# Theta and phi of the image two on moved ahead of the last folded-weight products of a passage, with a phi copy and waits rearranged

## The chip, the cores and the metric

One core of a Trainium2 chip runs the whole program. The metric is device time in microseconds (us); the kernel before has a median of 280.8 us over 3 runs (280.72 to 280.86). The engines are named as in the profile: PE is TensorE, DVE is VectorE, ACT is ScalarE, POOL is GpSimd, and SP is SyncE, which here only issues DMAs.

## The reference, cut to what matters

The input x has 16 images of 256 channels by 32x32 pixels. Per image there is a self-attention whose keys and values are pooled 2x2, then a residual sum, and then a filter over the channels:

```python
theta = einsum('bchw,kc->bkhw', x, theta_w)              # 32 channels, 1024 pixels
phi   = pool2(einsum('bchw,kc->bkhw', x, phi_w))         # 32 channels, 256 pixels
beta  = softmax(einsum('bnk,bkm->bnm', theta, phi))      # 1024 x 256
g     = pool2(einsum('bchw,kc->bkhw', x, g_w))           # 128 channels, 256 pixels
o_in  = einsum('bcm,bnm->bcn', g, beta)                  # 128 x 1024
x     = gamma * einsum('bchw,kc->bkhw', o_in, o_w) + x
out   = x + einsum('fc,bchw->bfhw', tpl, x)              # tpl: a 256x256 circulant, 27 taps wide
```

All of it is fp32. The kernel folds the output projection and the channel filter into one 256x128 weight ("folded weights", w2), so that an image's output is (identity + filter) of x plus w2 times o_in. Each fp32 operand of most products is split into a high and a low part, so a product takes three matmuls: high*high, high*low, low*high.

## The kernel before, in words

An image is numbered n = 2i + par, with i from 0 to 7 and par 0 or 1. Its 1024 pixels are treated in two halves h of 512, its output in two channel tiles f of 128. `over_images` calls `image(i, par)` of each engine: the first pair and the last pair are written out, the six pairs between run in a hardware loop whose body holds two images. I call one `image(i, par)` a passage. In passage n the engines finish image n (probabilities, attention, folded-weight products, output), do the scores of image n + 1, and the theta and phi projection of image n + 2. The order on each engine is the order in which the code is written; semaphores tie the engines together.

The names that matter, with the lines of before:

- `theta_phi` (L1053, matmuls at L1069) writes theta and phi of the image two on into the psum bank psY[:, 1]. That bank also holds o_in of half 1, so it waits for `o_in_lo_ready[1]`.
- ACT copies theta out of that bank as the high part (`theta_high`, L591), copies it once more to further rows of theta_aug (`theta_copy`, L597); DVE takes the low part (`theta_low`, L781), pools phi (`pool_phi`, L774) and takes phi's low part (`split_phi`, L793) after ACT's high part (`phi_high`, L639). `phi_copy` (L644, ACT) puts a second copy of phi's high part on other rows.
- `g_projection` (L1074) and `pool_g` (L800) make g; `g_transposed` (L1098) turns it into the bank psV[:, 0]; `gT_high` (ACT L624) and `gT_low` (DVE L804) split it.
- `scores` (L1113) writes two psum tensors, psX for half 0 and psZ for half 1. DVE takes the row maxima (`maxima`, L839), ACT the exponentials with their sums (`exp_sums`, L604) and the logarithm (`ln_sums`, L610); DVE makes a shift of them and writes it into rows of theta_aug (`shifts`, `turn_shifts`, `spread_shifts`, L844 to L879).
- `scores_transposed` (L1129) then writes the shifted scores, transposed, over psX and psZ; ACT's `probabilities_high` (L620) and `probabilities` (L615) take the exponential twice, POOL's `prob_low` (L486) the low part. The next image's `scores` overwrites psX and psZ, so it waits for `prob_ready`.
- `attention_input_high` and `attention_input_low` (L1184, L1190) make o_in; ACT or DVE split it (`o_in_high`, `o_in_low`); `filter_x` (L1045 to L1047, L1159) adds the channel filter of x; `add_high_attention` (L1204) and `add_low_attention` (L1208) the folded-weight products; `out_of_psum` (ACT L635 for f = 1, DVE L824 for f = 0) writes y, which SP stores.

Theta's high part is the first work of ACT's passage; in passage n it belongs to image n + 1 (`ni, npar`):

```python
if has_next(i, par):
    theta_high(ni, npar, 0)
    theta_high(ni, npar, 1)
probabilities_high(i, par, 0)
```

## Time and profile before

| | before |
|---|---|
| median of the runs | 280.8 us |
| the profiled execution's own time | 281.36 us |
| its span, from first to last instruction | 279.6 us |
| ACT busy | 234.8 us, 84% of the span |
| DVE busy | 219.4 us, 78% |
| POOL busy | 189.3 us, 68% |
| PE's granted clock | 1.0 of full speed (2.4 GHz) in every slice |
| HBM over the span | 122 GB/s |

Busy time is the time an engine spends in instructions that the profile counts. The duration of a matmul row is longer than its distance to the next matmul's start, since matmuls overlap; distances between starts are what a row of matmuls takes.

### The profile page before, as it was taken

Reading aid. Unit: us, or ns where it says so; the run is one execution under the profiler, and the core shown is the slowest. Engines: PE = TensorE matmul, PEld = TensorE weight load, DVE = VectorE, ACT = ScalarE, POOL = GpSimd, SP = SyncE. Lnnn points to the kernel's source line nnn. Section 1 sums busy time; section 2 is a strip of 40 time slices with the busy share of each in tenths; the row PEclk is TensorE's granted clock in tenths of the full one; section 3 lists DMA queues with packets and bytes.
Section 4 is the critical chain, followed back from the end, with each engine's and each line's share of the span. In section 5 each row is a group of like instructions: output and inputs, shape, how many; then the busy total and the mean of one; then the engine's idle time right before and its main releaser. Section 6 shows DMA issues by size and latency. Waiting matters only on the chain.

```text
span 279.6 us, 4395 instructions
## 1 busy us (share of the span) xinstructions
PE 268.3 (96%) x1168; PEld 187.8 (67%) x1168; DVE 219.4 (78%) x396; ACT 234.8 (84%) x531; POOL 189.3 (68%) x119
## 2 busy tenths in 40 slices
PE   7999999999999999999999999999999999999995
PEld 3456677676776767677676667767677676767863
DVE  4877977878778686887968788787877878787873
ACT  4789779797996979799797988979799797979862
POOL 1588987969486785958678497767949677683300
PEclk9999999999999999999999999999999999999999
DMA  7874455262654606355361645526164461406034
GB/s 205 240 207 79 151 179 167 90 155 105 194 154 166 181 32 177 136 186 159 142 146 61 199 142 179 167 112 169 64 196 150 173 173 74 122 0 194 2 154 150
DMA packets 17380, 40.10 MB, mean 143 GB/s; under 512 B 2654, under 2 KB 3578, under 8 KB 17214
## 3 DMA queue, kind: packets, MB, share of 16 engines
q1 hardware_dynamic: 16682, 39.53, 45.9%
q10 hardware_dynamic: 688, 0.46, 0.5%
q8 instruction: 4, 0.07, 0.1%
q14 instruction: 6, 0.05, 0.1%
HBM read 17.45 MB, written 16.78 MB: 122 GB/s over the span
## 4 chain that ended last, share of the span: by engine, by line
PE 56%; ACT 30%; issue 7%; DMA 3%; DVE 1%; POOL 1%; SPq 1%; ACTq 0%; DVEq 0%; POOLq 0%
PE psY L1069 10%; ACT prob_hi L620 9%; ACT prob L615 8%; PE psV L1204 8%; PE psY L1184 6%; ACT theta_aug L591 4%; PE psV L1208 4%; PE psZ L1113 4%; PE psY L1190 3%; ACT theta_aug L597 3%; DMA x_raw<-x 3%; PE psY L1204 2%; PE psV L1047 2%; PE psV L1045 2%; PE psV L1046 2%
## 5 line engine op out<-in xcount | busy, mean ns | idle before, releaser
L486 POOL TENSOR_TENSOR prob_lo<-prob,prob_hi 128x1024 fp32r<-128x1024 f32 x30 | 72.0, 2398 | 53.9 <-ACT prob L615 53.9
L479 POOL TENSOR_TENSOR x_lo<-x_raw,x_hi 128x1024 fp32r<-128x1024 f32 x30 | 71.6, 2387 | 9.8 <-ACT x_hi L586 8.0
L528 POOL TENSOR_TENSOR x_raw<-x_raw 128x512 f32<-128x512 f32 x28 | 36.2, 1292 | 0.0
L586 ACT CAST x_hi<-x_raw 128x1024 fp32r<-128x1024 f32 x30 | 31.1, 1037 | 1.0 <-DMA x_raw<-x 0.6
L813 DVE TENSOR_TENSOR o_in_lo<-psY,o_in_hi 128x512 fp32r<-128x512 f32 x30 | 20.7, 690 | 11.0 <-ACT o_in_hi L628 10.6
L839 DVE TENSOR_REDUCE neg_max<-psX 128x4 f32<-128x1024 f32 x15 | 18.4, 1225 | 13.0 <-PE psX L1113 13.0
L604 ACT ACTIVATE psX<-psX,neg_max 128x256 f32<-128x256 f32 x60 | 27.3, 460 | 1.4 <-DVE neg_max L839 1.4
L604 ACT ACTIVATE psZ<-psZ,neg_max 128x256 f32<-128x256 f32 x60 | 27.9, 494 | 0.0
L624 ACT CAST gT_hi<-psV 128x256 fp32r<-128x256 f32 x15 | 5.6, 373 | 24.4 <-PE psV L1098 24.4
L1184 PE MATMUL psY<-prob_hi,gT_hi 128*128 128x512 f32 x60 | 24.3, 405 | 0.5 <-ACT prob_hi L620 0.4
L1184 PE MATMUL psY<-prob_hi,gT_lo 128*128 128x512 f32 x60 | 23.7, 395 | 0.0
L781 DVE TENSOR_TENSOR theta_aug<-psY,theta_aug 32x512 fp32r<-32x512 f32 x30 | 20.6, 686 | 2.5 <-ACT theta_aug L591 1.7
L774 DVE TENSOR_REDUCE psY<-psY 32x128 f32<-32x512 f32 x30 | 20.9, 696 | 2.1
L635 ACT COPY y<-psV 128x512 f32<-128x512 f32 x30 | 17.8, 594 | 2.0 <-PE psV L1208 2.0
L1190 PE MATMUL psY<-prob_lo,gT_hi 128*128 128x512 f32 x60 | 19.1, 400 | 0.2 <-POOL prob_lo L486 0.2
L597 ACT CAST theta_aug<-theta_aug 32x512 fp32r<-32x512 f32 x30 | 18.5, 619 | 0.7
L591 ACT CAST theta_aug<-psY 32x512 fp32r<-32x512 f32 x30 | 17.3, 576 | 2.1 <-PE psY L1069 0.8
L879 DVE TENSOR_TENSOR theta_aug<-psZ,own_tile 16x512 fp32r<-16x512 f32 x28 | 17.9, 678 | 0.5
L839 DVE TENSOR_REDUCE neg_max<-psZ 128x4 f32<-128x1024 f32 x15 | 18.2, 1215 | 0.0
L620 ACT ACTIVATE prob_hi<-psX 128x1024 fp32r<-128x1024 f32 x16 | 16.4, 1025 | 1.1 <-PE psX L1129 0.7
L1069 PE MATMUL psY<-x_raw,proj_raw 128*64 128x512 f32 x64 | 17.0, 616 | 0.0
L620 ACT ACTIVATE prob_hi<-psZ 128x1024 fp32r<-128x1024 f32 x16 | 16.4, 1028 | 0.5 <-PE psZ L1129 0.2
(231 smaller groups left out, 730.8 us busy)
## 6 DMA issues: line engine op xcount, KB each, us to landing
x_raw<-x SPq DMA_DIRECT2D x30, 512.0 KB, 4.6
out<-y SPq DMA_DIRECT2D x15, 1024.0 KB, 4.1
x_edge<-x_hi SPq DMA_DIRECT2D x56, 52.0 KB
x_edge<-x_lo SPq DMA_DIRECT2D x28, 52.0 KB
x_raw<-x SPq DMA_DIRECT2D x4, 256.0 KB, 4.2
x_edge<-x_hi SPq DMA_DIRECT2D x8, 104.0 KB
out<-y SPq DMA_DIRECT2D x3, 256.0 KB, 2.0
x_edge<-x_lo SPq DMA_DIRECT2D x4, 104.0 KB
```

Of the source, the lines that this page charges most:

```text
L479: nc.gpsimd.tensor_tensor(x_lo[:, par, :, cols], x_raw[:, par, :, cols], x_hi[:, par, :, cols].bitcast(F32), ALU.subtract).then_inc(x_lo_r ...
L486: nc.gpsimd.tensor_tensor(prob_lo[:, h], prob[:, h], prob_hi[:, h].bitcast(F32), ALU.subtract).then_inc(prob_lo_ready, 1)
L528: nc.gpsimd.tensor_tensor(x_raw[:, par, 0, cols], x_raw[:, par, 0, cols], x_raw[:, par, 1, cols], ALU.add).then_inc(x_summed[h], 1)
L586: nc.scalar.copy(x_hi[:, par, :, cols], x_raw[:, par, :, cols]).then_inc(x_hi_ready[h], 1)
L591: nc.scalar.copy(theta_aug[0:K, par, h * HALF:(h + 1) * HALF], thetaphi_rows(h)[0:K, :]).then_inc(theta_hi_ready, 1)
L604: last = nc.scalar.activation(tiles[:, t, :], tiles[:, t, :], ACT.Exp, bias=neg_max[:, col:col + 1], accum_out=exp_sum[:, col:col + 1])
L620: nc.scalar.activation(prob_hi[:, h], scores_ps[h][:, :, :], ACT.Exp).then_inc(prob_hi_ready, 1)
L839: nc.vector.tensor_reduce(neg_max[:, h * NT:(h + 1) * NT], tiles, AXIS.X, ALU.max, negate=True).then_inc(neg_max_ready, 1)
L1069: last = nc.tensor.matmul(thetaphi_rows(h), weights, x_raw[:, par, t, h * HALF:(h + 1) * HALF], start=t == 0, stop=t == CT - 1)
L1184: nc.tensor.matmul(o_in_bank(i, par, h), g_part[:, t, :], prob_hi[:, h, t, :], start=t == 0 and g_part is gT_hi, stop=False)
L1190: last = nc.tensor.matmul(o_in_bank(i, par, h), gT_hi[:, t, :], prob_lo[:, h, t, :], start=False, stop=t == MT - 1)
L1204: nc.tensor.matmul(out_bank(i, par, h, f), w2_part, o_in_hi[:, h, :], start=False, stop=False)
```

## The change

Six edits:

1. PE: `theta_phi` of the image two on and `g_transposed` of the next image stand directly behind the last `filter_x` of a passage, ahead of the four high and two low folded-weight products of half 1. Those six are ordered f = 1 complete, then f = 0.
2. PE: `scores_transposed` of half 1 goes ahead of the first `g_projection`; the second `g_projection` goes ahead of `attention_input_high` of half 0.
3. ACT: `gT_high` and `theta_high` of half 0 stand at the end of a passage, ahead of the last `out_of_psum`; `theta_high` of half 1, both `theta_copy` and then `phi_high` stand between `probabilities` of half 0 and `probabilities_high` of half 1. `phi_high` now waits for `phi_copied`.
4. `phi_copy` goes from ACT (which read SBUF) to DVE (which reads the pooled phi in psum, as `phi_high` does).
5. DVE: `theta_low` of half 1 goes behind the second `pool_g`.
6. PE: semaphore waits that other waits of PE imply are left out, in `theta_phi`, `g_transposed`, `scores`, `filter_x`, `attention_input_high`, `add_high_attention` and `add_low_attention`.

The same reordering is made where the first passage is written out. No product, split or transfer is added or dropped.

On PE, the end of a passage in the loop, before: the filter of half 1 with f = 1 (L1045 to L1159), the six folded-weight products (L1204, L1208), theta and phi (L1069), the transposes of g (L1098).

```order
L1045 MATMUL psV<-x_hi,band_mix_hi 128x512
L1046 MATMUL psV<-x_lo,band_mix_hi 128x512
L1047 MATMUL psV<-x_hi,band_mix_lo 128x512
L1159 MATMUL psV<-x_edge,edge_w 128x512
L1204 MATMUL psV<-o_in_hi,w_hi 128x512
L1204 MATMUL psV<-o_in_hi,w_lo 128x512
L1204 MATMUL psY<-o_in_hi,w_sum_hi 128x512
L1204 MATMUL psY<-o_in_hi,w_sum_lo 128x512
L1208 MATMUL psV<-o_in_lo,w_hi 128x512
L1208 MATMUL psY<-o_in_lo,w_sum_hi 128x512
L1069 MATMUL psY<-x_raw,proj_raw 64x512 x2
L1069 MATMUL psY<-x_raw,proj_diff 64x512 x2
```

The same place of the changed kernel, whose lines are 5 to 14 further down (theta and phi L1074, transposes L1104, folded-weight products L1217 and L1222):

```order
L1050 MATMUL psV<-x_hi,band_mix_hi 128x512
L1051 MATMUL psV<-x_lo,band_mix_hi 128x512
L1052 MATMUL psV<-x_hi,band_mix_lo 128x512
L1170 MATMUL psV<-x_edge,edge_w 128x512
L1074 MATMUL psY<-x_raw,proj_raw 64x512 x2
L1074 MATMUL psY<-x_raw,proj_diff 64x512 x2
L1104 MATMUL psV<-ident,g_pool 128x128 x2
L1217 MATMUL psV<-o_in_hi,w_hi 128x512
L1217 MATMUL psV<-o_in_hi,w_lo 128x512
L1222 MATMUL psV<-o_in_lo,w_hi 128x512
L1217 MATMUL psY<-o_in_hi,w_sum_hi 128x512
L1217 MATMUL psY<-o_in_hi,w_sum_lo 128x512
```

Theta and phi and the transposes start six matmuls earlier, and the six products are now the last work of the passage.

On ACT, the beginning of passage 1 (written out ahead of the loop, ordered as in it), before: theta's high part L591, the probabilities of half 0 (psX) and half 1 (psZ) L620 and L615, phi's high part L639, theta's copies L597, phi's copy L644.

```order
L591 CAST theta_aug<-psY 32x512 x2
L620 ACTIVATE prob_hi<-psX 128x1024
L615 ACTIVATE prob<-psX 128x1024
L639 CAST phi_aug<-psY 32x256
L597 CAST theta_aug<-theta_aug 32x512
L644 CAST phi_aug<-phi_aug 32x256
L620 ACTIVATE prob_hi<-psZ 128x1024
L597 CAST theta_aug<-theta_aug 32x512
L615 ACTIVATE prob<-psZ 128x1024
```

The same place after, from the end of the passage before it; phi's high part is L646 there:

```order
L624 CAST gT_hi<-psV 128x256
L591 CAST theta_aug<-psY 32x512
L635 COPY y<-psV 128x512
L620 ACTIVATE prob_hi<-psX 128x1024
L615 ACTIVATE prob<-psX 128x1024
L591 CAST theta_aug<-psY 32x512
L597 CAST theta_aug<-theta_aug 32x512 x2
L646 CAST phi_aug<-psY 32x256
L620 ACTIVATE prob_hi<-psZ 128x1024
L615 ACTIVATE prob<-psZ 128x1024
```

The first probabilities are the first work of the passage (they follow the output copy L635 of the passage before); three of theta's copies stand ahead of phi's high part, and phi's copy is gone from ACT.

On DVE, the beginning of passage 14 (written out behind the loop, ordered as in it), before: g's low part L804, theta's low part L781, the pooling of phi and g L774, phi's low part L793, the row maxima L839.

```order
L804 TENSOR_TENSOR gT_lo<-psV,gT_hi 128x256
L781 TENSOR_TENSOR theta_aug<-psY,theta_aug 32x512
L774 TENSOR_REDUCE psY<-psY 32x128 x2
L774 TENSOR_REDUCE g_pool<-psV 128x128
L781 TENSOR_TENSOR theta_aug<-psY,theta_aug 32x512
L793 TENSOR_TENSOR phi_aug<-psY,phi_aug 32x256
L774 TENSOR_REDUCE g_pool<-psX 128x128
L839 TENSOR_REDUCE neg_max<-psX 128x4
```

The same place after, with phi's copy L792, phi's low part L797 and theta's low part L780:

```order
L808 TENSOR_TENSOR gT_lo<-psV,gT_hi 128x256
L780 TENSOR_TENSOR theta_aug<-psY,theta_aug 32x512
L773 TENSOR_REDUCE psY<-psY 32x128 x2
L792 CAST phi_aug<-psY 32x256
L773 TENSOR_REDUCE g_pool<-psV 128x128
L797 TENSOR_TENSOR phi_aug<-psY,phi_aug 32x256
L773 TENSOR_REDUCE g_pool<-psX 128x128
L780 TENSOR_TENSOR theta_aug<-psY,theta_aug 32x512
L843 TENSOR_REDUCE neg_max<-psX 128x4
```

Phi's copy is new ahead of both poolings of g, and theta's second low part moved from ahead of phi's low part to behind the second pooling of g.

The diff, without the parts that rearrange the written-out first passage on ACT and DVE:

```diff
@@ ACT
             def phi_high(i, par):
-                act.wait_ge(phi_pooled, from_second(2, i, par, 2))
+                if is_second(i, par):
+                    act.wait_ge(phi_pooled, 2)
+                else:
+                    act.wait_ge(phi_copied, from_second(1, i, par, 1))
                 nc.scalar.copy(phi_aug[0:K, par, :], phi_pool_ps()).then_inc(phi_hi_ready, 1)
-
-            def phi_copy(i, par):
-                act.wait_ge(phi_hi_ready, from_second(1, i, par, 1))
-                nc.scalar.copy(phi_aug[2 * K:3 * K, par, :], phi_aug[0:K, par, :].bitcast(F32)).then_inc(phi_copied, 1)
...
-                if has_next(i, par):
-                    theta_high(ni, npar, 0)
-                    theta_high(ni, npar, 1)
                 probabilities_high(i, par, 0)
                 probabilities(i, par, 0)
                 if has_next(i, par):
+                    theta_high(ni, npar, 1)
+                    theta_copy(ni, npar, 0)
+                    theta_copy(ni, npar, 1)
                     phi_high(ni, npar)
-                    theta_copy(ni, npar, 0)
-                    phi_copy(ni, npar)
                 probabilities_high(i, par, 1)
-                if has_next(i, par):
-                    theta_copy(ni, npar, 1)
                 probabilities(i, par, 1)
...
                 if has_next_but_one(i, par):
                     x_high(i + 1, par, 1)
+                gT_high(ni, npar)
+                if has_next_but_one(i, par):
+                    theta_high(i + 1, par, 0)
                 out_of_psum(i, par, 1, 1)
-                gT_high(ni, npar)
@@ DVE
+            def phi_copy(i, par):
+                dve.wait_ge(phi_pooled, from_second(2, i, par, 2))
+                nc.vector.tensor_copy(phi_aug[2 * K:3 * K, par, :], phi_pool_ps()).then_inc(phi_copied, 1)
...
                 pool_phi(ni, npar, 1)
+                phi_copy(ni, npar)
                 pool_g(ni, npar, 0)
-                theta_low(ni, npar, 1)
                 split_phi(ni, npar)
                 pool_g(ni, npar, 1)
+                theta_low(ni, npar, 1)
                 maxima(ni, npar, 0)
@@ PE
-                        if is_mixed(i):
-                            pe.wait_ge(x_summed[h], from_third(1, i, par, 1))
-                        else:
+                        if t == 0 and is_mixed(i) and h == 0:
+                            pe.wait_ge(x_summed[1], from_third(1, i, par, 1))
+                        elif t == 0 and not is_mixed(i):
                             pe.wait_ge(x_loaded[h][par], 16)
...
             def scores(i, par, h):
-                pe.wait_ge(theta_lo_ready, upto(2, i, par, h + 1))
-                pe.wait_ge(theta_copied, upto(2, i, par, h + 1))
-                pe.wait_ge(phi_ready, from_second(1, i, par, 1))
-                pe.wait_ge(phi_copied, from_second(1, i, par, 1))
-                if is_mixed(i) and h == 0:
+                if is_second(i, par):
...
+                elif h == 0:
                     pe.wait_ge(g_pooled, upto(2, i, par, 2))
-                pe.wait_ge(prob_ready, upto(2, i, par, h - 1))
+                else:
+                    pe.wait_ge(theta_lo_ready, upto(2, i, par, 2))
+                    pe.wait_ge(prob_ready, upto(2, i, par, 0))
...
+                scores_transposed(i, par, 1)
                 g_projection(ni, npar, 0)
-                scores_transposed(i, par, 1)
                 filter_x(i, par, 0, 0)
+                g_projection(ni, npar, 1)
                 attention_input_high(i, par, 0)
-                g_projection(ni, npar, 1)
                 filter_x(i, par, 0, 1)
...
                 filter_x(i, par, 1, 0)
                 filter_x(i, par, 1, 1)
+                if has_next_but_one(i, par):
+                    theta_phi(i + 1, par)
+                g_transposed(ni, npar)
                 for f in (1, 0):
                     add_high_attention(i, par, 1, f)
-                for f in (1, 0):
                     add_low_attention(i, par, 1, f)
...
-                if has_next_but_one(i, par):
-                    theta_phi(i + 1, par)
-                else:
+                if not has_next_but_one(i, par):
                     filter_x(ni, npar, 1, 0)
-                g_transposed(ni, npar)
```

## Rows read from the trace of the kernel before

**Rows 1.** The page's busy time of the engines, with share of the span and instructions.

```profile
PE 268.3 (96%) x1168; PEld 187.8 (67%) x1168; DVE 219.4 (78%) x396; ACT 234.8 (84%) x531; POOL 189.3 (68%) x119
```

**Rows 2.** Waits of PE: engine, line, waited for, us in total, times, longest.

```profile
PE psZ L1113 <- ACT prob L615: 3.9, 12, 0.4
```

**Rows 3.** Timeline of PE, the wait ahead of scores in psZ: start, us, instruction, idle before.

```profile
142.43 0.62 PE L1190 MATMUL psY<-prob_lo,gT_hi 128*128 128x512 f32 x2
...
143.34 0.71 PE L1113 MATMUL psZ<-phi_aug,theta_aug 96*128 96x256 f32 x4 [0.29 <-ACT prob L615]
...
258.10 0.66 PE L1190 MATMUL psY<-prob_lo,gT_hi 128*128 128x512 f32 x2
...
258.85 0.72 PE L1113 MATMUL psZ<-phi_aug,theta_aug 96*128 96x256 f32 x4
```

**Rows 4.** Timeline of PE, starts of theta and phi in four passages.

```profile
50.69 1.08 PE L1069 MATMUL psY<-x_raw,proj_raw 128*64 128x512 f32 x4
...
133.39 1.08 PE L1069 MATMUL psY<-x_raw,proj_raw 128*64 128x512 f32 x4
...
149.81 1.08 PE L1069 MATMUL psY<-x_raw,proj_raw 128*64 128x512 f32 x4
...
248.89 1.08 PE L1069 MATMUL psY<-x_raw,proj_raw 128*64 128x512 f32 x4
```

**Rows 5.** Timeline of PE, one passage's landmarks: transposes, scores transposed, scores, attention, folded weights.

```profile
135.26 0.44 PE L1098 MATMUL psV<-ident,g_pool 128*128 128x128 f32 x2
...
135.45 0.71 PE L1129 MATMUL psX<-theta_aug,phi_aug 112*128 112x512 f32 x2
...
141.85 0.74 PE L1113 MATMUL psX<-phi_aug,theta_aug 96*128 96x256 f32 x4
...
143.89 0.43 PE L1184 MATMUL psY<-prob_hi,gT_hi 128*128 128x512 f32 x1
...
148.34 0.39 PE L1204 MATMUL psV<-o_in_hi,w_hi 128*128 128x512 f32 x1
...
149.50 0.39 PE L1208 MATMUL psY<-o_in_lo,w_sum_hi 128*128 128x512 f32 x1
```

**Rows 6.** Timeline of ACT, the first half of that passage.

```profile
135.73 0.37 ACT L624 CAST gT_hi<-psV 128x256 fp32r<-128x256 f32 x1 [1.69 <-PE psV L1098]
...
136.00 1.18 ACT L591 CAST theta_aug<-psY 32x512 fp32r<-32x512 f32 x2
...
137.20 1.02 ACT L620 ACTIVATE prob_hi<-psX 128x1024 fp32r<-128x1024 f32 x1
...
138.12 1.02 ACT L615 ACTIVATE prob<-psX 128x1024 f32<-128x1024 f32 x1
...
139.40 0.62 ACT L597 CAST theta_aug<-theta_aug 32x512 fp32r<-32x512 f32 x1
...
140.05 0.40 ACT L644 CAST phi_aug<-phi_aug 32x256 fp32r<-32x256 f32 x1
...
140.48 1.03 ACT L620 ACTIVATE prob_hi<-psZ 128x1024 fp32r<-128x1024 f32 x1
...
142.17 1.03 ACT L615 ACTIVATE prob<-psZ 128x1024 f32<-128x1024 f32 x1
```

**Rows 7.** Timeline of DVE, the same passage.

```profile
135.48 0.69 DVE L824 TENSOR_TENSOR y<-psY,y 128x512 f32<-128x512 f32 x1
...
136.14 0.42 DVE L804 TENSOR_TENSOR gT_lo<-psV,gT_hi 128x256 fp32r<-128x256 f32 x1
...
138.87 0.69 DVE L774 TENSOR_REDUCE g_pool<-psV 128x128 f32<-128x512 f32 x1
...
140.31 0.41 DVE L793 TENSOR_TENSOR phi_aug<-psY,phi_aug 32x256 fp32r<-32x256 f32 x1
...
141.10 0.69 DVE L774 TENSOR_REDUCE g_pool<-psX 128x128 f32<-128x512 f32 x1 [0.38 <-PE psX L1047]
...
147.41 0.69 DVE L813 TENSOR_TENSOR o_in_lo<-psY,o_in_hi 128x512 fp32r<-128x512 f32 x1
```

More of the change, by code:

```diff
@@ L704, in _ @@
             probabilities_high(0, 0, 0)
+            probabilities(0, 0, 0)
             theta_high(0, 1, 1)
-            probabilities(0, 0, 0)
             probabilities_high(0, 0, 1)
@@ L1172, in attention_input_high @@
             def attention_input_high(i, par, h):
-                if h == 0 and has_next(i, par):
-                    if not is_first(i, par):
-                        pe.wait_ge(out_evacuated[1][0], upto(1, i, par, 0))
-                elif has_next(i, par):
-                    pe.wait_ge(theta_lo_ready, upto(2, *following(i, par), 2))
-                    pe.wait_ge(phi_ready, from_second(1, *following(i, par), 1))
-                pe.wait_ge(gT_lo_ready, upto(1, i, par, 1))
-                pe.wait_ge(prob_ready if is_last(i, par) else prob_hi_ready, upto(2, i, par, h + 1))
+                if is_first(i, par):
+                    pe.wait_ge(gT_lo_ready, 1)
+                    if h == 1:
+                        pe.wait_ge(theta_lo_ready, 4)
+                        pe.wait_ge(phi_ready, 1)
+                if h == 0 or is_first(i, par) or is_last(i, par):
+                    pe.wait_ge(prob_ready if is_last(i, par) else prob_hi_ready, upto(2, i, par, h + 1))
                 for t in range(MT):
@@ L1312, in _ @@
             filter_x(0, 0, 1, 1)
+            theta_phi(1, 0)
+            shifts_to_rows(0, 1)
+            pe.wait_ge(out_evacuated[0][0], 1)
+            g_transposed(0, 1)
             add_high_attention(0, 0, 1, 0)
```

36 lines of the change are left out of this document (22 added, 14 removed).

## The prediction, before the changed kernel was run

> **What bounds the kernel now.** I read three views, in this order: the page's busy times, the waits of PE, and the timelines of one passage on PE, ACT and DVE. The busy times make PE the bound: 96% of the span, ACT next with 84% [rows 1]. The waits say what PE lacks: one line stands out, the scores of the next image into psZ, which wait for ACT's second exponential of half 1, 12 times, 3.9 us in all [rows 2]. So PE is full except for one hole in each of the passages 2 to 13, and that hole is made by ACT.
>
> How large is the hole? Matmuls start 0.234 us apart: from 143.89 to 149.50 there are 24 of them [rows 5]. The two matmuls at 142.43 are therefore through at 142.90, and the scores start at 143.34 [rows 3]: 0.44 us in which PE issues nothing. The same row calls only 0.29 us of it idle, as it counts from the modelled end of the matmul before.
>
> This choice matters. The recorded waits would give back 3.9 us, the distances between starts more (below). The Trainium skill, "Perfetto Trace Analysis", section "Identifying the Most-Contended Engine", says that matmul busy time is a poor measure of how near TensorE is to its limit, because the matmuls are pipelined. By that rule I take the distances; by the recorded waits the sum would end at 276.9 us, which is kept as a rival.
>
> Why is ACT late? In the passage that starts theta and phi at 133.39 and ends at 149.81 [rows 4], call S the start of the transposed scores, 135.45 [rows 5]. The transposed scores of half 0 are two matmuls (0.47 us), but ACT takes them up only at 137.20, S + 1.75, because the two high parts of theta stand ahead of them at 136.00 [rows 6]. The last exponential starts at 142.17 and lasts 1.03 us, to S + 7.75; PE starts 0.14 us behind it, at S + 7.89. Without the hole it would start at S + 7.45.
>
> **The floor of a passage.** That passage is 149.81 - 133.39 = 16.42 us; less the hole of 0.44 us it is 15.98 us. The number of matmuls stays, so 15.98 us is what a passage takes if nothing is late. Twelve passages, from 50.69 to 248.89 [rows 4], take 198.20 us, 16.52 us each (every second one is longer, with a larger hole).
>
> **Does the hole go?** ACT after the change, from S on. The drain from matmul to ACT: the transposes at 135.26 are followed by the next matmul at 135.45, and ACT starts at 135.73, 0.28 us behind [rows 5, 6]. So the first exponential starts at S + 0.47 + 0.28 = S + 0.75. Then, by distances between starts [rows 6]: exponential to exponential 0.92; second exponential with phi's high part behind it 1.28 (138.12 to 139.40); the second high part of theta 0.60 (half of 136.00 to 137.20); two copies of theta at 0.65 (139.40 to 140.05); exponential to exponential 0.92; the last one 1.03. Sum: S + 0.75 + 0.92 + 1.28 + 0.60 + 1.30 + 0.92 + 1.03 = S + 6.80, and PE 0.14 us later at S + 6.94. PE gets there at S + 7.45. The hole goes, with 0.5 us to spare; phi's copy, a slot of 0.43 us (140.05 to 140.48), has left ACT.
>
> **What is late next?** Five places, each with its spare time.
>
> 1. *Scores into psX*, at 141.85 = S + 6.40 [rows 5] both before and after, as the same matmuls stand between, in another order. They wait for the second pooling of g on DVE. One way to it is over ACT: phi's high part ends at S + 0.75 + 0.92 + 1.28 + 0.60 + 1.30 = S + 4.85; then phi's low part 0.41 and a step of 0.03, the pooling 0.69 [rows 7], and a release like 0.14: S + 6.12. Spare 0.28 us.
> 2. The other way is DVE's own queue. The transposes now end six matmuls (1.40 us) before S: they start at S - 1.59, ACT's copy of them 0.47 us later, theta's first high part 0.27 behind it, the output copy 0.60 behind that [rows 5, 6]; I give that copy 0.59 us, an estimate from theta's 0.60 with as many columns. It ends at S + 0.34, and DVE's subtraction for the output, which needs it, starts at S + 0.37. From there: 0.66 to g's low part, 2.73 to the first pooling of g (135.48, 136.14, 138.87 [rows 7]), phi's copy 0.44, pooling 0.72, phi's low part 0.44, pooling 0.69, release 0.14: S + 6.19. Spare 0.21 us.
> 3. *Theta and phi*, now at the place where the folded-weight products start (148.34 [rows 5]). They need the low part of o_in, half 1, which ends at 147.41 + 0.69 = 148.10 [rows 7]. With a release of 0.14 the spare is 0.10 us; before it was over a microsecond.
> 4. *The second projection of g* overwrites psX, so it needs the second exponential of half 0: S + 0.75 + 0.92 + 1.02 + 0.14 = S + 2.83. PE gets there behind four transposed scores, six and three matmuls, 13 x 0.234 = S + 3.04. Spare 0.21 us. The first projection needs the output copy of place 2, S + 0.34 + 0.14, and comes at S + 0.94.
> 5. *The added wait*, phi's high part for phi's copy. Behind it in ACT's queue are both exponentials of half 1, and behind these the scores into psZ. DVE's copy ends at S + 0.37 + 0.66 + 2.73 + 0.41 = S + 4.17; ACT gets there at S + 4.47. Spare 0.30 us.
>
> None of the five is late by these rows, so no new hole is charged; but four of the spares are 0.1 to 0.3 us, and that is what the upper part of the range is for.
>
> **Costs without a row.** DVE's copy of phi from psum isn't in the trace. Its bounds are ACT's copy of the same 32x256 numbers, 0.40 us (140.05 [rows 6]), and DVE's pooling of 512 columns, 0.69 us (138.87 [rows 7]). I take 0.41 us, the row of phi's low part, which reads the same 32x256 from the same bank (140.31). At 0.69 us place 2 would be 0.07 us late, about 0.9 us over 13 passages.
>
> The Trainium skill, "VectorE: DVE Perf Modes", section "The TRN2 errata — SBUF-src ops pay a fixed extra latency per instruction", gives VectorE 120 cycles plus one per element from psum at 0.96 GHz, an estimate of 0.39 us here, so it leaves place 2 with 0.02 us more. The same table charges ScalarE 224 cycles from SBUF, an estimate of 0.40 us for the copy that is dropped, and the row at 140.05 shows 0.40 us.
>
> Waits of PE left out: each is implied by another, so they can't cost time by themselves. Their gain is bounded by the gap ahead of theta and phi, where four waits stood: 149.50 to 149.81 is 0.31 us, 0.08 us over the distance of two matmuls; 0 to 0.08 us in each of 14 passages, up to 1.1 us. I take 0, since the change of weights and type falls in the same gap.
>
> DMAs: none is moved or added on SP's queue. The store of an image waits for DVE's last subtraction, which moves from S + 0.03 to S + 0.37, and nobody needs its room until a passage later. Theta and phi need POOL's sum of x 1.4 us sooner; POOL is busy 68% [rows 1], and the sum is issued behind its second low part of the probabilities.
>
> **Sum.** Passages 2 to 13: 198.20 - 12 x 15.98 = 6.44 us. Passage 14 has a hole of its own: 258.85 - 258.10 - 0.47 = 0.28 us [rows 3]. The written-out beginning and end I leave as they are. The profiled execution took 281.36 us by itself; 281.36 - 6.72 = 274.64 us. The median of the runs, 280.8 us, is 0.56 us below that execution, so I predict 274.1 us.
>
> **Rivals.**
>
> - *Part of the hole comes back.* The spares of places 1 to 4 are used up by releases slower than 0.14 us, or the recorded 3.9 us is all that returns: 281.36 - 3.9 - 0.56 = 276.9 us. For it: the spares are small and four in number. Against it: no row of DVE or POOL shows these engines late at these places.
> - *The hole only moves.* If phi's high part is 0.28 + 0.54 = 0.82 us later than I have it, the scores into psX wait as long as those into psZ did: 280.8 us. 0.54 us is 16.52 - 15.98.
> - *Slower.* The same chain, from that point on. Phi's high part followed the exponentials of half 0 directly; now theta's high part and two copies, 1.90 us, are ahead of it, and phi's low part, the second pooling of g and the scores queue up behind it. If the ACT work from the first exponential on, 4.10 us to the end of phi's high part, is 1.0 us late, a passage is 15.98 + 1.0 - 0.28 = 16.70 us, 12 x 0.18 = 2.2 us more than before: 283.0 us. Against it: that is a quarter longer than rows taken at the same load of ACT.
> - *More comes back.* The waits left out pay their 1.1 us and the written-out first passage some: 272.8 us.
>
> **How the numbers follow.** The forecast, 274.1 us, has a chance of 0.58, with a range of its own of 273.0 to 275.4 us; part of the hole 0.22; more 0.08; the hole moves 0.05; slower 0.07. A measurement of this kernel tells about 0.2% from no change. Faster is then 0.58 + 0.22 + 0.08 = 0.88, the same 0.05, slower 0.07. The range of 271.8 to 278.3 us takes in the first three cases and the bounds of the copy and the waits, and leaves out some 0.12 to 0.15.
>
> **What would show it.** In the profile after: theta and phi 15.98 us apart; no wait of the scores into psZ for ACT; the first exponential 0.75 us behind the transposed scores; scores into psX at S + 6.40; DVE's copy at 0.41 us; the low part of o_in through before theta and phi start. A wait of PE for DVE's pooling of g at the scores, or for DVE's low part of o_in at theta and phi, would make the prediction wrong and give the place; passages of 15.98 us with a total far from 274 us would mean that the beginning or the end changed.

## The result, and the profile after the change

The changed kernel takes 269.75 us (median of 4 runs, 269.68 to 269.78), the kernel before 280.83 us beside it; the ratio is 0.9595, with a 95% interval of 0.9568 to 0.9623. The gain is 11.1 us. The prediction had 6.7 us, and the time lies below its range.

The page's busy line of after answers [rows 1]. PE is at 98% of a shorter span, and its weight loads (PEld) went from 67% to 71%.

```profile
PE 261.7 (98%) x1168; PEld 190.4 (71%) x1168; DVE 223.0 (83%) x410; ACT 227.2 (85%) x517; POOL 189.5 (71%) x119
```

The waits of PE of after (engine, line waited for: us in total, times, longest). The line of [rows 2], scores into psZ for ACT's exponential, has no successor; the largest line that is left is a single wait at the start of the program.

```profile
PE psX L1227 <- DVE idle_operand L763: 1.5, 1, 1.5
```

The timeline of PE of after: theta and phi of passages 2, 8 and 14, and the landmarks of one passage between. The columns are those of [rows 3 to 5], and the rows answer theirs.

```profile
48.18 1.08 PE L1074 MATMUL psY<-x_raw,proj_raw 128*64 128x512 f32 x4
...
130.22 0.63 PE L1140 MATMUL psX<-theta_aug,phi_aug 112*128 112x512 f32 x2
...
136.24 0.39 PE L1170 MATMUL psV<-x_edge,edge_w 78*128 78x512 f32 x1
136.47 0.63 PE L1124 MATMUL psX<-phi_aug,theta_aug 96*128 96x256 f32 x4
136.94 0.62 PE L1201 MATMUL psY<-prob_lo,gT_hi 128*128 128x512 f32 x2
137.41 0.64 PE L1124 MATMUL psZ<-phi_aug,theta_aug 96*128 96x256 f32 x4
137.88 0.40 PE L1195 MATMUL psY<-prob_hi,gT_hi 128*128 128x512 f32 x1
...
142.04 0.40 PE L1170 MATMUL psV<-x_edge,edge_w 78*128 78x512 f32 x1
142.37 1.08 PE L1074 MATMUL psY<-x_raw,proj_raw 128*64 128x512 f32 x4
...
236.57 0.65 PE L1074 MATMUL psY<-x_raw,proj_raw 128*64 128x512 f32 x2
```

Twelve passages, 48.18 to 236.57, take 188.39 us, 15.70 us each, against 198.20 us [rows 4]. In this passage S is 130.22. The two matmuls at 136.94 are followed by the scores into psZ at 137.41, 0.47 us later: the hole is gone. And the four scores matmuls, which took 0.58 us into psX (141.85 to 142.43) and 0.55 us into psZ (143.34 to 143.89) before [rows 3, 5], take 0.47 us each. The prediction didn't have that.

ACT and DVE of after in this passage answer [rows 6, 7]: the exponentials, phi's high part; phi's copy, the second pooling of g, the low part of o_in.

```profile
130.88 1.02 ACT L620 ACTIVATE prob_hi<-psX 128x1024 fp32r<-128x1024 f32 x1 [0.54 <-PE psX L1140]
...
134.62 0.36 ACT L646 CAST phi_aug<-psY 32x256 fp32r<-32x256 f32 x1
...
135.81 1.00 ACT L615 ACTIVATE prob<-psZ 128x1024 f32<-128x1024 f32 x1
```

```profile
133.79 0.41 DVE L792 CAST phi_aug<-psY 32x256 fp32r<-32x256 f32 x1
...
135.46 0.69 DVE L773 TENSOR_REDUCE g_pool<-psX 128x128 f32<-128x512 f32 x1
...
141.38 0.69 DVE L817 TENSOR_TENSOR o_in_lo<-psY,o_in_hi 128x512 fp32r<-128x512 f32 x1
```

Where the 11.58 us between the two profiled executions (281.36 and 269.78 us) came from: the twelve passages gave 9.81, passage 1 gave 0.31 and passage 14 gave 0.72 us, and the execution before was 0.79 us late already at 14 us (its second theta and phi start at 14.62, those of after at 13.82), ahead of any difference in the order of work. These add up to 11.63 us; the written-out first passage took 0.05 us back.

### The profile page after: what moved, and what is told of

It is laid out like the page before. It is cut to its first block, busy times and chain, and to the rows that moved or that the text cites. A ratio compares the mean times of both kernels' runs of the same rounds, so it can differ in the third digit from the quotient of the medians.

```text
span 268.1 us, 4281 instructions
## 1 busy us (share of the span) xinstructions
PE 261.7 (98%) x1168; PEld 190.4 (71%) x1168; DVE 223.0 (83%) x410; ACT 227.2 (85%) x517; POOL 189.5 (71%) x119
## 4 chain that ended last, share of the span: by engine, by line
PE 95%; ACT 2%; DMA 1%; DVE 1%; issue 1%; DVEq 0%
PE psY L1074 11%; PE psY L1195 11%; PE psV L1217 8%; PE psV L1050 7%; PE psV L1051 7%; PE psV L1052 7%; PE psY L1201 5%; PE psV L1222 4%; PE psZ L1140 3%; PE psY L1217 3%; PE psX L1124 3%; PE psX L1140 3%; PE psZ L1124 3%; PE psX L1052 2%; PE psX L1051 2%; PE psX L1050 2%
## 5 line engine op out<-in xcount | busy, mean ns | idle before, releaser
L604 ACT ACTIVATE psX<-psX,neg_max 128x256 f32<-128x256 f32 x60 | 26.7, 445 | 3.6 <-DVE neg_max L843 2.7
L620 ACT ACTIVATE prob_hi<-psX 128x1024 fp32r<-128x1024 f32 x16 | 16.4, 1026 | 8.5 <-PE psX L1140 8.5
L780 DVE TENSOR_TENSOR theta_aug<-psY,theta_aug 32x512 fp32r<-32x512 f32 x30 | 20.6, 686 | 0.9
L635 ACT COPY y<-psV 128x512 f32<-128x512 f32 x30 | 17.5, 584 | 1.7 <-PE psV L1222 1.7
L591 ACT CAST theta_aug<-psY 32x512 fp32r<-32x512 f32 x30 | 17.3, 576 | 1.1 <-PE psY L1074 0.7
L597 ACT CAST theta_aug<-theta_aug 32x512 fp32r<-32x512 f32 x30 | 17.1, 618 | 0.4
L1074 PE MATMUL psY<-x_raw,proj_raw 128*64 128x512 f32 x64 | 17.0, 615 | 0.1
L813 DVE CAST o_in_hi<-psY 128x512 fp32r<-128x512 f32 x15 | 10.4, 691 | 7.6 <-PE psY L1201 7.6
```

The source lines that it names most:

```text
L604: last = nc.scalar.activation(tiles[:, t, :], tiles[:, t, :], ACT.Exp, bias=neg_max[:, col:col + 1], accum_out=exp_sum[:, col:col + 1])
L1074: last = nc.tensor.matmul(thetaphi_rows(h), weights, x_raw[:, par, t, h * HALF:(h + 1) * HALF], start=t == 0, stop=t == CT - 1)
```

## The experiments

Two theories stood at the start for what came back beyond the hole, 0.28 us a passage. Theory one: a wait that is released just as PE arrives makes the matmuls behind it slow, and these releases are no longer late. Theory two: the waits that edit 6 leaves out. A third question came up on the way: which edits the hole needs.

### Waits put back (edit 6 undone)

```diff
 def scores(i, par, h):
+    pe.wait_ge(theta_lo_ready, ...)
+    pe.wait_ge(theta_copied, ...)
+    pe.wait_ge(phi_ready, ...)
...
```

> The kernel after, with every TensorE wait of the kernel before put back (the last edit undone, all else as after). Theory one (late release: a wait that is released just as TensorE reaches it makes the short scores matmuls behind it slow, and the number of waits costs nothing): 269.75 us, within 0.3. Theory two (the waits left out gave the 0.28 us by which a passage fell below the floor of 15.98 us): 13 passages by 0.18 to 0.28 us, so 272.1 to 273.4 us.

Measured 269.98 us (269.67 to 271.5). Its twelve passages take 188.39 us, the same as in after to the hundredth. Theory two falls: in the order of after the waits left out are worth nothing. The runs below that undo edit 1, edit 3, edit 4 or VectorE's order have these waits put back too.

### The second g projection behind the attention product (its part of edit 2 undone)

```diff
-                g_projection(ni, npar, 1)
                 attention_input_high(i, par, 0)
+                g_projection(ni, npar, 1)
```

> The kernel after, with the second g projection behind the attention product's first part again, as before (the second edit undone), so that POOL's part of g ends about when TensorE reaches the scores into psX. Theory one (late release costs the short matmuls 0.08 to 0.13 us): the four scores matmuls go from 0.47 to about 0.56 us, 0.10 to 0.13 us per passage over 14 passages, 271.2 to 271.6 us. Theory two (number of waits): nothing changes, 269.75 us, within 0.3. If the wait is longer than a late release, the idle time itself is added, and the trace shows it as TensorE's wait for POOL.

Measured 272.07 us (271.5 to 273.0), above theory one's bound of 271.6 us, with passages of 15.83 us: 0.13 us longer, as theory one has it, at one site, the scores into psX, with no wait of PE's matmuls to see. (The passages make 1.6 us; the profiled execution took 271.50 us, inside the range, and the runs spread more than those of after.) The wait is for DVE's pooling, not for POOL as I expected. It shows in the weight loads. A matmul's weights are loaded by an instruction of its own, and the profile keeps these in a row of their own, PEld. Its waits, in the columns of [rows 2], name DVE's pooling of g in each passage. In the kernel before:

```profile
PEld psX L1113 <- DVE g_pool L774: 3.5, 12, 0.3
```

and in this run:

```profile
PEld psX L1124 <- DVE g_pool L773: 4.2, 14, 0.3
```

After has no such line. The timeline of PEld, at the loads for the scores into psX, in before, at the passage of [rows 5]:

```profile
141.85 0.54 PEld L1113 LDWEIGHTS psX<-phi_aug,theta_aug 96*128 96x128 f32 x4 [0.29 <-DVE g_pool L774]
```

in after, at the passage shown above:

```profile
136.24 0.66 PEld L1124 LDWEIGHTS psX<-phi_aug,theta_aug 96*128 96x128 f32 x4
```

and in this run:

```profile
137.13 0.54 PEld L1124 LDWEIGHTS psX<-phi_aug,theta_aug 96*128 96x128 f32 x4 [0.30 <-DVE g_pool L773]
```

In after the load starts at 136.24, one matmul ahead of the scores at 136.47, while the edge product still runs. In before and in this run it starts together with the scores, since DVE's pooling of g holds it. The Trainium skill, "TensorE: Matmul & The Clock Gate", section "Architectural detail: the array is 16× 32×32, not 1× 128×128", says that TensorE's queue can pull a weight load ahead of matmuls in flight. The rows of after agree (0.23 us ahead), and those of before show what is lost when a release comes too late for it.

### Two doses at the same wait

```diff
+                nc.vector.tensor_tensor(filler[:, 0:64], idle_operand[:, 0:64]..., idle_operand[:, 256:320]..., ALU.subtract)
                 pool_g(ni, npar, 1)
```

> The kernel after, with one subtraction of 128x64 elements into a tile that nobody reads on VectorE ahead of the pooling of g's second half (about 0.2 us, worked out from 0.41 us at 256 columns and 0.69 us at 512). Pooling then ends at about S + 6.13 us instead of S + 5.93, which is 0.12 us ahead of the scores into psX and behind the place where their first weight load stands in after (0.23 us ahead of them). Theory one, sharpened by the weight-load rows (a release counts from the weight load, one matmul ahead, not from the matmul): the four scores matmuls take between 0.47 and 0.58 us, about 0.05 us a passage more, 270.0 to 270.9 us, and a weight-load wait for VectorE stands at each. Rival (only a wait at the matmul itself costs, by its length): 269.75 us, nothing moves.

> As the run with 64 columns, with 192 (about 0.34 us): pooling ends at about S + 6.27 us, the place where TensorE reaches the scores into psX. Theory one: the four matmuls take 0.57 to 0.58 us as in before, 0.10 us a passage, 13 to 14 passages, 271.1 to 271.4 us. Rival (a matmul wait costs its own length): 0.00 to 0.05 us a passage, 269.75 to 270.4 us.

Measured 270.18 us (269.98 to 272.01) with 64 columns, 271.98 us (271.91 to 273.83) with 192. The second is above its bound of 271.4 us, because in every second passage the pooling ended behind the scores' place, not at it. Call *lead* the time from the end of DVE's pooling to the place where the scores would start, 0.23 us behind the start of the edge product. Passages alternate between two leads. The timelines of DVE and PE, two successive passages of the run with 64 columns:

```profile
119.94 0.68 DVE L774 TENSOR_REDUCE g_pool<-psX 128x128 f32<-128x512 f32 x1
...
120.51 0.39 PE L1173 MATMUL psV<-x_edge,edge_w 78*128 78x512 f32 x1
...
120.74 0.69 PE L1127 MATMUL psX<-phi_aug,theta_aug 96*128 96x256 f32 x4
...
121.26 0.64 PE L1204 MATMUL psY<-prob_lo,gT_hi 128*128 128x512 f32 x2
...
135.63 0.68 DVE L774 TENSOR_REDUCE g_pool<-psX 128x128 f32<-128x512 f32 x1
...
136.27 0.39 PE L1173 MATMUL psV<-x_edge,edge_w 78*128 78x512 f32 x1
...
136.50 0.63 PE L1127 MATMUL psX<-phi_aug,theta_aug 96*128 96x256 f32 x4
...
136.97 0.63 PE L1204 MATMUL psY<-prob_lo,gT_hi 128*128 128x512 f32 x2
```

and one passage of the run with 192 columns:

```profile
120.92 0.69 DVE L774 TENSOR_REDUCE g_pool<-psX 128x128 f32<-128x512 f32 x1
...
121.36 0.39 PE L1173 MATMUL psV<-x_edge,edge_w 78*128 78x512 f32 x1
...
121.66 0.74 PE L1127 MATMUL psX<-phi_aug,theta_aug 96*128 96x256 f32 x4
...
122.24 0.64 PE L1204 MATMUL psY<-prob_lo,gT_hi 128*128 128x512 f32 x2
```

First: the pooling ends at 120.62, the scores belong at 120.74, lead 0.12; they start in time but take 0.52 us, 0.05 lost. Second: lead 136.50 - 136.31 = 0.19, 0.47 us, nothing lost. Third: the pooling ends at 121.61 for a place at 121.59, lead -0.02; the scores start 0.07 late and take 0.58 us, 0.18 lost. In before the lead is 0.04 us (pooling through at 141.79, edge product at 141.60) and 0.13 us is lost. All four lie on one line: **loss = 0.165 us less the lead, and never below nothing.** So this wait on DVE has to be released 0.165 us ahead of its matmul to cost nothing, and from there on each hundredth counts whole. The rival, that only idle time ahead of the matmul counts, falls. That the filler costs elsewhere falls too: the passages lengthen by 0.03 and 0.15 us on the average (15.73 and 15.85 us), which is the mean loss at this place.

The loads say where the 0.165 us come from. In both passages with 64 columns the first weight load of the scores starts 0.05 us behind the end of the pooling, at 120.68 and 136.37: 0.06 us ahead of the scores in the first, 0.13 in the second. The first loses 0.05 us, the second nothing. So this load has to start 0.11 us ahead of the matmul's place, and its step from the release makes up the rest.

### VectorE's order of before (edit 5 undone)

```diff
                 pool_g(ni, npar, 0)
+                theta_low(ni, npar, 1)
                 split_phi(ni, npar)
                 pool_g(ni, npar, 1)
-                theta_low(ni, npar, 1)
```

> The kernel after with the waits of before, and with VectorE's second low part of theta ahead of phi's low part and the second pooling of g again (that part of the fifth edit undone). Pooling then ends 0.44 to 0.72 us later (phi's low part waits for ScalarE in after, so that theta's 0.69 us is partly covered): the lead of 0.25 to 0.32 us becomes -0.12 to -0.47 us. By theory one's response (loss = 0.165 us less the lead) a passage loses 0.28 to 0.63 us, 273.4 to 278 us; the trace's own lead has to give the loss in each passage within 0.02 us. Rival (only the time behind the matmul counts): 0.12 to 0.47 us, 271.3 to 275.9 us.

Measured 276.57 us (276.51 to 277.87), passages of 16.21 us, 0.51 us longer than in after. This is the line's test outside the range that it was read from. The timeline of DVE and PE in one passage:

```profile
122.36 0.69 DVE L773 TENSOR_REDUCE g_pool<-psX 128x128 f32<-128x512 f32 x1
...
122.46 0.39 PE L1164 MATMUL psV<-x_edge,edge_w 78*128 78x512 f32 x1
...
123.10 0.74 PE L1118 MATMUL psX<-phi_aug,theta_aug 96*128 96x256 f32 x4 [0.25 <-DVE g_pool L773]
...
123.68 0.63 PE L1195 MATMUL psY<-prob_lo,gT_hi 128*128 128x512 f32 x2
```

The lead is 122.69 - 123.05 = -0.36 us, so the line gives 0.525 us; measured is 0.41 us of late start plus 0.58 - 0.47, 0.52 us. The row calls only 0.25 us of that idle. The rival's bound of 275.9 us is passed.

The line holds for the passages in the loop, and for the written-out ones only where edit 6 is in. In passages 1 and 14 of before the scores into psX lose 0.29 us with leads of 0.04 and 0.03 us, where the line gives 0.13, and their load starts 0.22 us behind the pooling instead of 0.05; passage 14 of this run, which has the waits of before, loses 0.59 us at a lead of -0.26 us, where the line gives 0.42. With the waits left out, in the run with the second g projection behind the attention product, both passages lose what the line gives (0.12 and 0.13 us). So the waits left out look worth some 0.16 us in a written-out passage while a release there is late. In after none is late there, and so the run with the waits put back can't show it; no run changes them alone beside a late release.

### Phi's copy back on ScalarE (edit 4 undone)

```diff
                     phi_high(ni, npar)
+                    phi_copy(ni, npar)
                 probabilities_high(i, par, 1)
```

> The kernel after with the waits of before, and with phi's copy on ScalarE again, ahead of the second exponential (the fourth edit undone). The last exponential ends 0.40 to 0.43 us later, at about S + 7.0 us, 0.15 to 0.2 us ahead of the scores into psZ (S + 7.19) and 0.06 us behind their first weight load in after. Theory one: the scores into psZ take 0.50 to 0.55 us instead of 0.476, 0.03 to 0.08 us a passage, 270.1 to 270.9 us. Rival (only the matmul's own wait counts): 269.75 us. If the copy is dearer there than 0.43 us, an idle time shows ahead of psZ and comes on top.

Measured 272.87 us (272.82 to 274.37), passages of 15.91 us (the first of the twelve is 0.57 us longer, in theta's and phi's own matmuls, and is left out). The mechanism is theory one's, but 270.9 us was the upper bound: the copy costs more in this place. It reads the high part written directly ahead of it, so that nothing can overlap; that this is the reason is argued, not tested. The timeline of ACT, PEld and PE in one passage:

```profile
137.54 0.36 ACT L639 CAST phi_aug<-psY 32x256 fp32r<-32x256 f32 x1
...
137.94 0.40 ACT L644 CAST phi_aug<-phi_aug 32x256 fp32r<-32x256 f32 x1
...
138.36 1.03 ACT L620 ACTIVATE prob_hi<-psZ 128x1024 fp32r<-128x1024 f32 x1
...
139.29 1.02 ACT L615 ACTIVATE prob<-psZ 128x1024 f32<-128x1024 f32 x1
...
139.87 0.63 PE L1190 MATMUL psY<-prob_lo,gT_hi 128*128 128x512 f32 x2
...
140.42 0.54 PEld L1113 LDWEIGHTS psZ<-phi_aug,theta_aug 96*128 96x128 f32 x4 [0.36 <-issue]
...
140.45 0.72 PE L1113 MATMUL psZ<-phi_aug,theta_aug 96*128 96x256 f32 x4
```

From phi's high part to the exponential are 0.82 us instead of 0.27 (134.62 to 134.89 in after), so the copy takes 0.55 us of ACT's queue, not 0.43. The exponential ends at 140.31, 0.03 us ahead of where the scores belong (139.87 + 0.47 = 140.34); they start 0.11 us late and then take the 0.55 us of before [rows 3, 5]: 0.19 us lost, and the passages are 0.21 us longer. Here the line stands near 0.22 us less the lead. The hole of before lies on it: the exponential ends at 143.20 [rows 6], 0.30 us behind the place at 142.90, and 0.44 us of hole and 0.08 us of slow scores are lost, 0.52 us.

But 0.22 us does not belong to ACT. Where the run with the third edit undone (below) waits for ACT's exponential ahead of the second g projection, the lead is -0.39 us and 0.55 us are lost, and where the run with low attention earlier waits for ACT's copy, the lead is 0.06 us and 0.09 us are lost: both 0.16 us less the lead, as for DVE. What differs is the load. It starts 0.11 us behind the exponential here and 0.05 us behind the release there; the profile puts the load's idle time down to "issue" here and names the engine there. In every case the load has to start 0.11 us ahead of the matmul's place. Why it starts later in some places stays open.

### Low attention one matmul earlier

```diff
-                add_low_attention(i, par, 0, 1)
                 attention_input_low(i, par, 1)
+                add_low_attention(i, par, 0, 1)
```

> The kernel after with the low part of the attention product's second half one matmul earlier (ahead of the first half's low folded product), so that o_in's low part, for which theta's and phi's weight load waits 0.37 us in each passage of after, is ready 0.23 us earlier, at S + 11.6 instead of S + 11.85 us; the load would stand at S + 11.8. Theory one: the gap ahead of theta and phi (0.33 us from start to start instead of 0.23) goes, 0.09 us a passage over 12 or 13 passages, 268.5 to 268.7 us. Rival (the gap belongs to the change from 128x512 products on 128 output rows to the 64-row projection of theta and phi, whatever releases them): 269.75 us, the gap stays.

Measured 271.27 us (271.05 to 271.55), slower than after by 1.5 us and outside both expectations. The gap ahead of theta and phi is still there, and nothing holds the weight load now. The timeline of PE and PEld of this run, at theta and phi:

```profile
126.59 0.40 PE L1170 MATMUL psV<-x_edge,edge_w 78*128 78x512 f32 x1
...
126.92 0.20 PEld L1074 LDWEIGHTS psY<-x_raw,proj_raw 128*64 128x64 f32 x4 [0.37 <-issue]
...
126.92 1.08 PE L1074 MATMUL psY<-x_raw,proj_raw 128*64 128x512 f32 x4
```

The line of the PEld waits of after that the edit was to remove:

```profile
PEld psY L1074 <- DVE o_in_lo L817: 4.5, 12, 0.4
```

From the edge product to theta and phi are 0.33 us with the release early, as in after (142.04 to 142.37). In before, where o_in's low part is through 1.6 us ahead of the place (148.10 [rows 7], 149.73), the gap was the same: 149.50 to 149.81 [rows 4, 5], 0.31 us. So this gap is no late release, although the waits name one, and theory one was wrong to claim it. Why the load of theta's and phi's 64 columns isn't taken ahead stays open. The new loss stands elsewhere. The product that moved back releases ACT's output copy, and the filter's weight load into that bank now waits for it, by the PEld waits of this run:

```profile
PEld psV L1050 <- ACT y L635: 2.9, 13, 0.3
```

That costs 0.02 and 0.09 us in turn, and the twelve passages are 0.8 us longer together. A single wait for DVE of 0.6 us, behind the loop, makes up most of the rest.

### Which edits the hole needs

The first edit undone (theta, phi and the transposes behind the six products), the third undone (ScalarE's order of before), both in the kernel after. The cuts show the loop alone:

```diff
+                for f in (1, 0):
+                    add_high_attention(i, par, 1, f)
+                    add_low_attention(i, par, 1, f)
                 if has_next_but_one(i, par):
                     theta_phi(i + 1, par)
                 g_transposed(ni, npar)
-                for f in (1, 0):
-                    add_high_attention(i, par, 1, f)
-                    add_low_attention(i, par, 1, f)
```

> The kernel after with the waits of before, and with theta and phi and g's transposition behind the six folded-weight products again (the first edit undone). Both theories: the first exponential stands at about S + 1.5 us again, the hole ahead of the scores into psZ comes back with 0.44 to 0.51 us a passage, so 13 times 0.5 us gives about 276.5 us. Theory one adds 0.08 us a passage for the slow restart of the short scores matmuls behind it, about 277.5 us; theory two adds 0.18 to 0.28 us a passage for the waits, 279 to 280 us.

```diff
+                    theta_high(ni, npar, 0)
+                    theta_high(ni, npar, 1)
                 probabilities_high(i, par, 0)
...
+                out_of_psum(i, par, 1, 1)
                 gT_high(ni, npar)
-                    theta_high(i + 1, par, 0)
-                out_of_psum(i, par, 1, 1)
```

> The kernel after with the waits of before, and with ScalarE's queue in the order of before (the third edit undone), except that phi's copy stays on VectorE. The first exponential then stands behind the copies of theta and of g, at S + 1.1 to S + 1.5 us; phi's copy no longer stands ahead of it (0.43 us). Both theories: a hole of 0.1 to 0.5 us a passage, 271 to 276.5 us. Theory one adds 0.08 us a passage where the hole is left, theory two 0.18 to 0.28 us whether a hole is left or not.

Measured 284.68 us (284.48 to 286.04) and 281.2 us (281.08 to 282.95). Both lie above what either theory gave: with one of the two edits gone the kernel is no faster than before, or slower. The waits of PE of the first run:

```profile
PE psV L1050 <- ACT y L635: 6.7, 13, 0.6
```

and of the second:

```profile
PE psX L1050 <- ACT prob L615: 4.3, 14, 0.7
```

In the first, ACT's queue has the copy of the transposes and theta's high part ahead of the output copy. With these late, the copy is late, and the first g projection, which needs its bank, waits: edit 3 needs edit 1. In the second, ACT's first exponential starts behind theta's high parts, and the second g projection, which edit 2 moved ahead of the attention product, meets its bank full: edit 2 needs edit 3. A hole stands in each passage again, at another matmul.

Then the other way, the fourth edit alone in the kernel before, and with VectorE's order as well:

```diff
                 pool_phi(ni, npar, 1)
+                phi_copy(ni, npar)
                 pool_g(ni, npar, 0)
```

> The kernel before with the fourth edit alone: phi's copy on VectorE, ahead of the first pooling of g. ScalarE's last exponential ends 0.43 us earlier, 0.19 us ahead of the place where TensorE reaches the scores into psZ; by the response of the runs with a filler (nothing lost from 0.16 us of lead on) the whole hole and the slow start go, 0.51 + 0.07 us a passage. The second pooling of g, which stood idle 0.38 us for TensorE, comes 0.06 us later, and the scores into psX with it. Theory one: passages of about 16.0 us, 12 x 0.52 us less, about 274.4 us (273.8 to 275.5). Rival (the hole needs the new order of TensorE and ScalarE, as the runs without the first or the third edit lost the whole gain): 279 to 281 us.

> As the run with the fourth edit alone, and VectorE's pooling of g's second half ahead of the second low part of theta. The pooling is then no longer held by VectorE's queue, only by TensorE's products, as in before: lead 0.03 us, loss 0.13 us at the scores into psX. Theory one: passages of about 15.94 us, 0.06 us less than with the fourth edit alone, about 273.7 us. Rival (the queue of VectorE sets the scores into psX, and the loss there goes wholly): 272.5 us or less. A rival on the other side: as the run with the fourth edit alone, 279 to 281 us.

Measured 277.64 us (277.42 to 277.83) and 277.49 us (277.28 to 278.49): 3.1 and 3.3 us of gain, half of what theory one gave and between it and the rivals, and no difference between the two. The timeline of ACT of the first run:

```profile
136.28 1.02 ACT L615 ACTIVATE prob<-psX 128x1024 f32<-128x1024 f32 x1
...
137.47 0.36 ACT L646 CAST phi_aug<-psY 32x256 fp32r<-32x256 f32 x1 [0.17 <-DVE phi_aug L792]
```

Phi's high part waits for DVE's copy: it starts 1.19 us behind the exponential (136.28 to 137.47) instead of 0.91 us as in before. That eats 0.28 of the 0.43 us that ACT was to win, and the scores into psZ still lose 0.30 us (lead -0.08 us). In the order of after three theta copies stand in between, and the wait is covered. The second run shows how losses nest. The loss at the scores into psX falls by 0.13 us, and the passages stay at 16.30 us, since ACT's exponential, not the scores, sets when PE goes on; PE loses as much more at psZ.

## Why the prediction was too small

**What bounds the kernel** and **Does the hole go?** held. PE is the bound and the hole was ACT's doing. The first exponential came at S + 0.66 us (S + 0.75 predicted), the last ended at S + 6.59 (6.80), and the distance of the low attention products to the scores into psZ went back to 0.47 us. By the starts in all twelve passages the hole gave 0.50 us each on the average, 6.0 us in all. The choice to price it by distances between starts and not by the recorded 3.9 us was right.

**The floor of a passage** is the step that failed. It took a passage, subtracted the hole, and called the rest, 15.98 us, what a passage takes if nothing is late. A passage of after takes 15.70 us: 0.28 us of that rest went as well, 12 x 0.28 = 3.4 us. Two things were late in it, each too short to show as a wait of a matmul:

- the scores into psX, released 0.04 us ahead: 0.13 us in each passage, 0.10 of them slow matmuls;
- the scores into psZ behind the hole: 0.07 us of slow start in each passage (0.55 to 0.48 on the average), 0.11 us with the attention matmul behind in the passage that was taken.

The passage from 133.39 to 149.81 then reads: 16.42 - 0.44 (hole) - 0.13 (scores into psX) - 0.11 (scores into psZ and the attention matmul behind) = 15.74 us, where after measures 15.70.

A third lateness was in the sum, but under a wrong name. The prediction put every second passage's greater length down to a larger hole. Of the 0.23 us by which these passages are longer, the hole makes 0.12; the rest is the first attention product, late in five of the twelve passages, by 0.11 us in four and 0.35 us in one, 0.8 us in all. In before, ACT's exponential ends at 121.86 and the product, which belongs at 121.95, starts at 122.00 with its weight load. The timeline of ACT, PEld and PE of the kernel before, there:

```profile
120.83 1.03 ACT L620 ACTIVATE prob_hi<-psX 128x1024 fp32r<-128x1024 f32 x1
...
121.72 0.40 PE L1047 MATMUL psV<-x_hi,band_mix_lo 128*128 128x512 f32 x1
...
121.97 0.19 PEld L1184 LDWEIGHTS psY<-prob_hi,gT_hi 128*128 128x128 f32 x1 [0.29 <-issue]
...
122.00 0.47 PE L1184 MATMUL psY<-prob_hi,gT_hi 128*128 128x512 f32 x1
...
122.31 0.40 PE L1184 MATMUL psY<-prob_hi,gT_lo 128*128 128x512 f32 x1
```

Its lead is 0.09 us, and its successor comes 0.59 us behind the product ahead of it instead of 0.47: 0.12 us lost by these rows, near the 0.13 us of the line at psZ. The passage from 133.39 has nothing of it, so it is not in the 15.98 us.

Over twelve passages: 12 x 0.50 (hole) + 12 x 0.13 (psX) + 12 x 0.07 (psZ) + 0.8 (attention) = 9.2 us of the 9.81. The rest, 0.6 us, is spread over the other groups of matmuls, about 0.01 us a passage in each; no run settles it.

The experiments above show the mechanism at psX (two doses, VectorE's order and the swapped order) and at psZ. That the same explains the first attention product in before is read from its rows alone.

**What is late next?** None of the five places became a wait of PE's matmuls. Places 1 and 2: scores into psX at S + 6.25 us (predicted 6.40), the pooling through at 136.15, S + 5.93, so 0.32 us to spare (0.25 in every second passage). Place 3: the low part of o_in through at 142.07, theta and phi at 142.37. But the spares were priced from 0.14 us behind a release. The runs show 0.16 to 0.22 us, so the places were judged with 0.02 to 0.08 us too little; the spares were large enough. Place 5, the added wait, is covered as predicted, and the run with the fourth edit alone shows the 0.28 us that it costs without edit 3. Place 4 holds only because of edit 3, as the run without it shows.

**Costs without a row.** DVE's copy took 0.41 us, as taken. The waits left out were taken at 0 and are worth 0 in the loop.

**Sum.** The passages brought 9.81 instead of 6.44 us (3.37 short). Passage 14 brought 0.72 instead of 0.28; passage 1, left as it was, 0.31; the late start of the profiled execution was 0.79 us where I took off 0.56. 3.37 + 0.44 + 0.31 + 0.23 = 4.35 us, less the 0.05 us that the first passage took back: 4.30 of the 4.35 us from 274.1 to 269.75 us. In passages 1 and 14 most of it is the same late release at psX: 0.28 of the 0.31 and 0.29 of the 0.44 us. The 0.23 us come from how the two profiled executions started, and are luck.

**Rivals.** "More comes back", at 272.8 us, had the right sign and the wrong cause: it counted on the waits left out. "The hole only moves" and "Slower" are what the kernel does when edit 1 or edit 3 is missing, at 284.7 and 281.2 us. I gave "The hole only moves" a place, the scores into psX; the two runs show two other ones, the banks of the two g projections.

## What to carry to other kernels

Ask of each wait ahead of a matmul whether it is released a weight load earlier than the matmul, not whether the matmul stands idle: read the PEld waits beside the PE waits, and compare the same group of matmuls behind an early and behind a late release. A floor made by taking one wait out of a passage still holds all the shorter ones, and here they came back together once the longest was gone, so the sum over one stall came out too small. Reordering edits that share banks between engines are one edit: with the first or the third left out the hole moved, and the kernel was 4 us slower than before or no faster.

## What the runs showed of the hardware

- A group of matmuls whose first weight load starts less than 0.11 us ahead of its place loses the difference. At the scores into psX in the loop, released by DVE, the load starts 0.05 us behind the release, and the loss is 0.165 us less the lead (leads of 0.19, 0.12, 0.04, -0.02 and -0.36 us: 0, 0.05, 0.13, 0.18 and 0.52 us lost), with no idle time in the matmul's row down to a lead of about nothing.
- Behind ACT both 0.16 and 0.22 us occur. At the scores into psZ and the first attention product, where the load starts 0.11 us behind the release, it is near 0.22 us (leads of 0.09, 0.03, -0.08 and -0.30: 0.12, 0.19, 0.30 and 0.52 us); at a g projection and a filter product, where it starts 0.05 us behind, 0.16 us (leads of 0.06 and -0.39: 0.09 and 0.55 us).
- Semaphore waits on PE that are satisfied long before cost nothing: with them 188.39 us over twelve passages, without them 188.39 us. In a written-out passage with a late release, the runs that have them lose 0.16 us more than the line gives; no run isolates this.
- A group of four 96x256 matmuls takes 0.47 us with its weights loaded ahead and 0.55 to 0.58 us when the first load starts with its matmul or 0.03 us ahead.
- Ahead of theta's and phi's projection (64 columns of weights) stands a gap of 0.1 us with the release 0.2, 0.5 or 1.6 us ahead of its place.
- The copy of 32x256 on ACT took 0.55 us of its queue where it reads what the instruction directly ahead of it wrote, and 0.43 us where another instruction stood between, for 0.40 us of its own in both.
